# Products with the values between the score pairs of a step, in an attention kernel on one core

**Profiler page.** The page is one execution under the profiler, slowest core; times in us unless marked ns, Lnnn a source line. Parts: engine busy times, 40 slices in busy tenths (PEclk is TensorE's granted clock), DMA queues, the critical chain, the costliest instruction groups (busy, mean ns, idle before and its releaser), DMA issues. The chain is left out here.

```text
span 782.1 us, 12667 instructions
## 1 busy us (share of the span) xinstructions
PE 610.8 (78%) x4084; PEld 277.0 (35%) x4084; DVE 493.2 (63%) x1601; ACT 426.0 (54%) x812; POOL 133.6 (17%) x171
## 2 busy tenths in 40 slices
PE   5287679999999999999999995837772479949850
PEld 2131122322323232223222223524651268637640
DVE  7469568889988889988899305796153023213522
ACT  4131557777777777777777773556431134424320
POOL 3039200000000000000000001351017700070025
PEclk9665779999999999999999995978985689989985
DMA  4513932222112222112221501000001401321022
GB/s 112 149 37 57 266 114 44 55 58 58 35 34 50 57 58 49 30 43 55 58 67 27 156 5 35 1 0 0 1 1 47 131 24 34 106 56 30 25 65 68
DMA packets 74147, 44.93 MB, mean 57 GB/s; under 512 B 36527, under 2 KB 66335, under 8 KB 73789
## 3 DMA queue, kind: packets, MB, share of 16 engines
q1 hardware_dynamic: 70192, 33.85, 17.3%
q0 software_dynamic: 3472, 9.73, 4.5%
q10 hardware_dynamic: 418, 0.54, 0.3%
HBM read 29.86 MB, written 14.11 MB: 56 GB/s over the span
## 5 line engine op out<-in xcount | busy, mean ns | idle before, releaser
L471 ACT ACTIVATE sb_probs<-psB 128x128 f32<-128x128 f32 (+7 forms) x256 | 166.4, 654 | 103.4 <-PE psB L566 103.4
L696 DVE TENSOR_REDUCE sb_max_parts<-psA 128x1 f32<-128x512 f32 x256 | 176.2, 688 | 61.7 <-PE psA L544 59.2
L544 PE MATMUL psA<-sb_k_operand,sb_q_operand 53*128 53x512 bf16 x512 | 175.0, 403 | 35.1 <-DMA sb_bias_table_parts<-bias_parts 24.6
L555 PE MATMUL psB<-sb_q_operand,sb_k_operand 53*128 53x512 bf16 x512 | 157.4, 388 | 14.0 <-ACT sb_probs L473 13.5
L473 ACT ACTIVATE sb_probs<-psB,sb_far_bias 128x896 f32<-128x896 f32 (+6 forms) x224 | 154.8, 691 | 0.0
L581 PE MATMUL psV<-sb_probs,sb_v_operand 128*32 128x512 f32 x1024 | 137.2, 608 | 0.2 <-ACT sb_probs L471 0.2
L701 DVE TENSOR_REDUCE sb_max_parts<-psA 128x1 f32<-128x352 f32 (+1 forms) x256 | 132.8, 519 | 0.2 <-DVE sb_max_parts L696 0.2
L566 PE MATMUL psB<-sb_bias_table_parts,sb_flip_b 128*128 128x160 bf16 (+2 forms) x864 | 98.6, 229 | 0.0
L566 PEld LDWEIGHTS psB<-sb_bias_table_parts,sb_flip_b 128*128 128x128 bf16 x864 | 51.0, 98 | 89.6 <-issue 89.6
L702 DVE CUSTOM_DVE_ANT_0 sb_band_scores<-psA,sb_bias_tables 128x160 f32<-128x160 f32 (+1 forms) x256 | 79.5, 311 | 0.0
L555 PEld LDWEIGHTS psB<-sb_q_operand,sb_k_operand 53*128 53x128 bf16 x512 | 28.5, 94 | 134.3 <-ACT sb_probs L473 75.1
(11 more groups left out here) (224 smaller groups left out, 644.5 us busy)
## 6 DMA issues: line engine op xcount, KB each, us to landing
sb_bias_table_parts<-bias_parts SPq DMA_DIRECT2D x16, 192.0 KB
slots_x<-sb_zero SPq DMA_DIRECT2D x2, 1472.0 KB, 10.2
slots_y<-t_ys SPq DMA_DIRECT2D x46, 64.0 KB, 1.5
sb_k_operand<-k_parts SPq DMA_DIRECT2D x30, 96.0 KB
sb_k_operand<-k_parts SPq DMA_DIRECT2D x90, 32.0 KB
wt_w<-in_w POOLq DMA_DIRECT2D x2, 1408.0 KB, 12.1
t_chunk<-slots_x SPq DMA_DIRECT2D x8, 320.0 KB
sb_bias_tables<-bias_vectors SPq DMA_DIRECT2D x16, 128.0 KB
```

The source lines that it names most:

```text
L471: ins = nc.scalar.activation(out[:, 0:edge], scores[:, 0:edge], ACT.Exp)
L544: nc.tensor.matmul(PA[slot % 3][:], QO[64 * a:64 * a + ROWS, p.set, 128 * qb:128 * qb + 128], KO[64 * a:64 * a + ROWS, p.set, at:at + 512] ...
L555: nc.tensor.matmul(PB[:, 1024 * a + lo:1024 * a + lo + 512], KO[64 * a:64 * a + ROWS, p.set, 128 * kb:128 * kb + 128], QO[64 * a:64 * a + ...
L696: nc.vector.tensor_reduce(mx[:, 0:1], score_bank(t, 0)[:], AX.X, ALU.max).then_inc(s["a_used"], 1)
```

**Old kernel.**

| what | before |
| --- | --- |
| median of 3 runs | 788.64 us (784.57 to 796.75) |
| the profiled execution | 783.93 us, span 782.1 us |
| TensorE matmul busy | 610.8 us (78%) |
| VectorE busy | 493.2 us (63%) |
| ScalarE busy | 426.0 us (54%) |
| granted TensorE clock, 240 to 360 us | 1.00 of full speed |

**Computes.**

```python
scores = jnp.einsum('bqhd,bkhd->bhqk', q, k) / math.sqrt(dh)
...
scores = scores + bias[None]
attn = jax.nn.softmax(scores, axis=-1)
context = jnp.einsum('bhqk,bkhd->bqhd', attn, v).reshape(B, S, D)
```

**Patch.** The products of key blocks 0 to 5 are issued in steps 5, 6, 8, 10, 12 and 14, and those of blocks 6 and 7 in steps 0 and 2 of the next turn, each between the first and the second score pair of the step. Before, they stood behind `band_T`, in steps 5, 6, 7, 9, 11, 13, 15, and in step 1 of the next turn. After the last turn two products are left instead of one.

```diff
-VALUES_AT = (5, 6, 7, 9, 11, 13, 15)
+VALUES_AT = (5, 6, 8, 10, 12, 14)
+VALUES_BEFORE = {0: 6, 2: 7}
...
                     scores_T(p, j, half, first)
                     if q:
                         scores(p, j, q, t, half)
+                    if half == 0 and j in VALUES_BEFORE and not first:
+                        values(p + -1, VALUES_BEFORE[j])
+                    if half == 0 and j in VALUES_AT:
+                        values(p, VALUES_AT.index(j))
                 band_T(p, j)
-                if j == 1 and not first:
-                    values(p + -1, NBLK - 1)
-                if j in VALUES_AT:
-                    values(p, VALUES_AT.index(j))
 
         steady(pe, do_pair)
-        values(Pair(0, 15), NBLK - 1)
+        for kb in VALUES_BEFORE.values():
+            values(Pair(0, 15), kb)
```

**Effect.** Run time went up by 5.2%.

The changed kernel takes 828.44 us (median of 10 runs, 826.85 to 832.2), the kernel before 788.70 us (median of 10 runs, 784.57 to 798.71). The ratio is 1.0517, with a 95% interval of 1.0481 to 1.0552: slower, by 39.7 us in the medians. The ratio is of the fast runs alone, without those of the kernel before that lay over 1.5% above its fastest, and so it is a little more than the quotient of the medians. The two profiled executions, with spans of 782.1 and 828.8 us, differ by 46.7 us, since the one of before lies at the low end of its runs.

A forecast was written before the change was run, and what follows sets the result against it. TensorE and VectorE shared the limit before; the lengthened loop through two PSUM buffers was to bind afterwards. 1.9 us more a turn over 16 turns, some 30 us, gave 788.6 + 30 = 818 us, between 803 and 832 us.

The forecast's parts named there:

- the mechanism: Steady attention: products moved ahead of ScalarE's signal lengthen the two-buffer loop to about 3.2 us, above the 2.98 us average before.
- The products aren't overtaken: Inside a step: products issued ahead of ScalarE's signal delay it, a step feeling about 1.0 us of their 1.06 us.
- The size of the ring: Loop from scores through exponentials to next scores in the same PSUM buffer: 2.19 + 1.0 = 3.2 us for two steps.
- The length of a turn: A pair of heads, 16 steps: about 25.8 us, 1.9 us more, with step 4 lighter and the chain switching at 5.
- The other side: Attention: loop hides more, even spread brings TensorE and VectorE to about 22.7 us a turn, near 771 us; faster 0.06.

**Why the prediction was right, and where it was too low.**

The forecast was 818 us, between 803 and 832, with slower at 0.86; 828.4 us was measured. It was right in the direction, in the mechanism and in the range, and low by 10 us in one term.

**The main cause.** The products with the values, 1.06 us of TensorE, moved ahead of the band matmuls that raise the signal for ScalarE. Only two PSUM buffers hold the transposed scores, and so step j + 2 can't start before the exponentials of step j are done. This ring (scores, band, exponentials, scores) had 2.19 us where no products stood in it, and fitted into the two steps that TensorE and VectorE need. With the products in it, it takes 3.29 us and sets the pace: a turn of 16 steps went from 23.84 to 26.54 us, and the kernel from 788.7 to 828.4 us. With nothing but the products ahead of the band, and both score pairs whole, the kernel already took 823.2 us (turn 25.99 us); with the products behind the band, in the same new steps, it took 786.4 us (turn 23.91 us). And when ScalarE's part of the ring was cut from 1.17 us to 0.60 us, the changed kernel and the kernel before had the same turn, 23.61 us.

**The products aren't overtaken.** The forecast took it that band and signal wait for products that stand ahead of them in the program. The trace agrees: products at 266.45, the next scores at 267.44, the band at 267.77. The Trainium skill, "TensorE: Matmul & The Clock Gate", section "Step-by-step: what each phase is for", says that of TensorE's instructions only weight loads are pulled ahead: "The MATMULs themselves stay in program order". The trace agrees with its second half, and shows no matmul out of order.

**The size of the ring.** This is the step that was mis-sized. It was put at 2.19 + 1.0 = 3.2 us and measured 3.29 us. The products did take 0.99 us from their start to that of the next scores (266.45 to 267.44), but splitting the score pairs costs another 0.1 us: from one score pair to the next it is 0.23 us (243.47 to 243.70 in the kernel before), from a score pair to the products 0.32 us (266.13 to 266.45). Products ahead of the band but behind both pairs, where nothing is split, gave a ring of 3.19 us.

**The length of a turn.** Followed through the steps, 25.8 us had come out, 1.9 us more than before; it was 26.54, 2.70 us more. In the trace a turn is seven rounds of the ring, of two steps each, 23.04 us in all where seven times 3.2 us are 22.4, and the steps 4 and 5, which took 3.50 us where 25.8 us leave 3.4. So the missing 0.7 us is for the most part that 0.1 us in each round. One round, from step 10 to step 12, took 3.37 us (262.76 to 266.13). Over 16 turns that makes 43 us instead of 30, near the 43.5 us by which the last context copy moved, and the medians moved by 39.7 us.

**The other side.** The strongest way to be faster was that the even spread would bring a turn to about 22.7 us. With the spread alone, products behind the band, a turn took 23.91 us and the kernel 786.4 us, ratio 0.9993 (0.9963 to 1.0023): the spread has no effect that can be measured, in either direction. This part of the sketch was wrong. VectorE waits for its first scores as long as before (10.8 against 11.0 us in 120 us), so the more even order doesn't close its gaps; which order would was not tried. Nor is 22.7 us, which is about what TensorE was busy in a turn before (114.0 of 120 us, of 23.84), a floor of fixed size: with the spread alone it was busy 116.7 of 120 us for as many matmuls, with more of the plain scores running apart from the transposed ones (40 of 160 against 30 of 162).

**A rival that the time alone would not rule out.** In the changed kernel VectorE waits 20.3 us in 120 us for the second half of its tile, its largest idle time, and one could read the loss from that. It is a consequence: with both score pairs issued before the products the kernel was still slow (823.2 us), and VectorE waited 18.2 us for the first half of its tile instead; with the pairs split as in the change but shorter exponentials it was quick (782.6 us), and the wait for the second half fell to 9.3 us. What the split of the pairs adds in the slow kernel is 0.55 us a turn, from 25.99 to 26.54 us: the seven rounds of the ring took 22.60 us without the split and 23.04 us with it, steps 4 and 5 took 3.40 and 3.50 us.

**What to carry to other kernels.**

Where an engine feeds another through two buffers, write down the ring from the start of one use of a buffer to its next: all that stands between the first instruction and the signal counts twice, as work and as latency of the ring. Filler work belongs behind the signal, even if the step looks more even with it inside; here the same work, in the same steps, took 786 us behind the signal and 823 to 828 us ahead of it. If every engine's busy share falls together after a change and the clock doesn't, look for such a ring and not for a slower engine. And don't take the largest idle time for the cause: here, when VectorE was given its second half early, its wait only moved to the first half (20.3 us, then 18.2 us of 120), and the kernel stayed slow.

**What the runs showed of the hardware that was not expected.**

Going from one kind of matmul to another on TensorE has a price. Two score pairs (53 rows each, with operands at partitions 0 and 64) follow each other after 0.23 us; from a score pair to the products, which use 128 rows and four groups of 32 columns, it takes 0.32 us, and to the band, with 128 rows and 128 columns, 0.31 us (243.70 to 244.01). One more switch in a step so costs about 0.1 us: in the changed kernel the step with products from 256.15 to 258.13 took 1.98 us, against 1.87 us before (241.60 to 243.47, with as many band matmuls). What makes the price isn't shown. One thing goes with it in the trace (kernel before, PEld is a weight load):

```profile
243.47 0.39 PE L555 MATMUL psB<-sb_q_operand,sb_k_operand 53*128 53x512 bf16 x1
...
243.49 0.10 PEld L555 LDWEIGHTS psB<-sb_q_operand,sb_k_operand 53*128 53x128 bf16 x1
...
243.70 0.38 PE L555 MATMUL psB<-sb_q_operand,sb_k_operand 53*128 53x512 bf16 x1
...
244.01 0.18 PEld L566 LDWEIGHTS psB<-sb_bias_table_parts,sb_flip_b 128*128 128x128 bf16 x3 [0.42 <-issue]
244.01 0.38 PE L566 MATMUL psB<-sb_bias_table_parts,sb_flip_b 128*128 128x160 bf16 x3
```

The weights of the second score pair are loaded 0.21 us ahead of its matmul, beside the first pair; those of the band are loaded only when its first matmul starts. A load of about 0.1 us that isn't hidden would look just like a price of switching, and no run keeps the two apart.

Two score matmuls in different halves of the array cost hardly more than one: holding one of the four back until it stood without a transposed partner made a step 0.23 us longer, 2.08 instead of 1.85 us, and 0.23 us is what a whole pair takes.
